# Moving three small softmax tensors to another place among the SBUF declarations of an attention and FFN kernel

### What does this kernel compute?

```python
def attn(x, wq, wk, wv, wo):                 # x: conditioned input [32, 32, 512]
    q, k, v = x @ wq, x @ wk, x @ wv         # 32, 8 and 8 heads of 128
    q = q * cos + rotate_half(q) * sin
    k = k * cos + rotate_half(k) * sin
    scores = einsum('bhtd,bhsd->bhts', q, repeat(k, 4)) / sqrt(128)
    att = softmax(where(tril, scores, -inf))
    return (att @ repeat(v, 4)) @ wo

x = x + attn(cond(x, weights, itok), wq, wk, wv, wo)
x = x + ffn(cond(x, weights2, itok), qweight, weight_scale, bias)   # fp8-rounded input, weights
```

### What does the change do?

The three tensors are no longer declared among those that live for the whole kernel, ahead of `ones_r`, but among those of the steady stage, between `o_lo` and `w_sum`. No instruction, no wait and no shape differs.

```diff
         col = sb("col", [P, 12])
-        s_max, s_sum, s_rec = (sb(n, [P, TPU * REP]) for n in ("s_max", "s_sum", "s_rec"))
         ones_r = sb("ones_r", [BIAS_ROWS, P], F32R)
 ...
                 o_lo = sb("o_lo", [P, TPU, REP * P], F32R, steady)
+                s_max = sb("s_max", [P, TPU * REP], F32, steady)
+                s_sum = sb("s_sum", [P, TPU * REP], F32, steady)
+                s_rec = sb("s_rec", [P, TPU * REP], F32, steady)
                 w_sum = sb("w_sum", [P, 4, 2, HD], F32, steady)
```

### Where does the old version spend its time?

How to read it: one execution, slowest core, us unless ns; L and a number is a source line. 1 busy time by engine, 2 the same in 40 slices (tenths; PEclk the granted TensorE clock), 3 DMA queues, 4 the chain that set the end, 5 groups by cost and what they waited for, 6 DMA issues and landing times.

```text
span 542.2 us, 9239 instructions
## 1 busy us (share of the span) xinstructions
PE 507.3 (94%) x3150; PEld 404.4 (75%) x3150; DVE 424.2 (78%) x660; ACT 251.1 (46%) x477; POOL 311.7 (57%) x310
## 2 busy tenths in 40 slices
PE   8997999849999999999999999999999999799990
PEld 6885888638888878887887888788878887588530
DVE  5455677696787978797879787977978788785797
ACT  3434256256364636463655346443736453223424
POOL 1247568869748774876578568856884754200002
PEclk9999999978999999999999999999999999999995
DMA  8317311302041022104010401040220015000004
GB/s 258 132 40 251 117 40 39 118 1 58 5 153 56 3 70 87 58 0 136 19 58 0 155 0 58 0 155 2 73 80 19 2 24 178 0 2 1 0 0 155
DMA packets 32644, 35.27 MB, mean 65 GB/s; under 512 B 2251, under 2 KB 22859, under 8 KB 32620
## 3 DMA queue, kind: packets, MB, share of 16 engines
q1 hardware_dynamic: 32620, 34.96, 19.8%
HBM read 28.66 MB, written 6.29 MB: 64 GB/s over the span
## 4 chain that ended last, share of the span: by engine, by line
PE 38%; POOL 29%; issue 23%; DVE 6%; DMA 2%; ACT 1%; POOLq 1%; SPq 0%; DVEq 0%; ACTq 0%
POOL q_rot L383 9%; POOL wq_lo L369 8%; PE bank L719 8%; PE bank L720 8%; PE bank L721 8%; POOL wo_lo L378 5%; DMA values<-v_st 2%; PE bank L691 2%; PE bank L692 1%; PE bank L693 1%; PE bank L784 1%; POOL w_sum L359 1%; POOL w_sum L362 1%; PE bank L842 1%; PE bank L662 1%
## 5 line engine op out<-in xcount | busy, mean ns | idle before, releaser
L383 POOL TENSOR_TENSOR q_rot<-q_rot,q_swap 128x512 f32<-128x512 f32 x64 | 88.1, 1377 | 57.2 <-DVE q_swap L1044 57.2
L719 PE MATMUL bank<-wo_hi,o_hi 128*128 128x512 f32 x256 | 101.9, 398 | 3.9 <-issue 3.5
L721 PE MATMUL bank<-wo_hi,o_lo 128*128 128x512 f32 x256 | 99.9, 390 | 0.0
L720 PE MATMUL bank<-wo_lo,o_hi 128*128 128x512 f32 x256 | 99.7, 390 | 0.0
L511 ACT ACTIVATE q_swap<-bank 64x512 f32<-64x512 f32 x80 | 47.7, 596 | 82.2 <-PE bank L721 35.3
L1092 DVE TENSOR_TENSOR xacc<-xacc,bank 128x512 f32<-128x512 f32 x64 | 43.6, 682 | 36.7 <-PE bank L721 36.6
L528 ACT ACTIVATE o_hi<-bank 128x512 fp32r<-128x512 f32 x64 | 33.1, 603 | 69.3 <-PE bank L784 69.3
L1044 DVE TENSOR_TENSOR q_swap<-q_swap,cst 128x512 f32<-128x512 f32 x80 | 62.4, 780 | 0.0
L719 PEld LDWEIGHTS bank<-wo_hi,o_hi 128*128 128x128 f32 x256 | 48.0, 188 | 17.7 <-issue 5.4
L721 PEld LDWEIGHTS bank<-wo_hi,o_lo 128*128 128x128 f32 x256 | 48.0, 188 | 10.4
L720 PEld LDWEIGHTS bank<-wo_lo,o_hi 128*128 128x128 f32 x256 | 48.1, 188 | 9.4
(11 more groups left out here) (161 smaller groups left out, 1091.5 us busy)
## 6 DMA issues: line engine op xcount, KB each, us to landing
raw_q<-in_L_attn_wq SPq DMA_DIRECT2D x16, 512.0 KB, 4.0
raw_o<-in_L_attn_wo SPq DMA_DIRECT2D x8, 1024.0 KB, 7.6
v_st<-values SPq DMA_DIRECT2D x16, 256.0 KB, 4.5
xacc<-in_x SPq DMA_DIRECT2D x4, 512.0 KB, 6.9
raw_k<-in_L_attn_wk SPq DMA_DIRECT2D x8, 256.0 KB, 4.3
values<-v_st SPq DMA_DIRECT2D x8, 256.0 KB, 2.0
out<-xacc SPq DMA_DIRECT2D x8, 256.0 KB, 2.0
raw_o<-in_L_attn_wv SPq DMA_DIRECT2D x1, 1024.0 KB, 7.5
```

What stands on the lines that cost most here:

```text
L383: pool.tensor_tensor(item_out(h, k), item_out(h, k), q_swap[(h + k) % 2][:], ALU.add).then_inc(rope_done, 1)
L719: pe.matmul(dst, l_hi, r_hi, start=(i == 0), stop=False)
L720: pe.matmul(dst, l_hi, r_lo, start=False, stop=False)
L721: mm = pe.matmul(dst, l_lo, r_hi, start=False, stop=(i == n - 1))
```

### What were the times without the change?

| | |
|---|---|
| median of 3 runs | 546.25 us (544.28 to 549.24) |
| the profiled execution, its own time | 544.28 us |
| its span in the trace | 542.2 us |
| PE (TensorE matmul) busy | 507.3 us (94% of the span) |
| DVE (VectorE) busy | 424.2 us (78%) |
| POOL (GpSimd) busy | 311.7 us (57%) |
| ACT (ScalarE) busy | 251.1 us (46%) |
| mean granted TensorE clock | 0.977 of full speed |

### What happened to the run time?

The kernel now needs 0.7% more time.

| | before | after |
|---|---|---|
| median of 20 runs | 545.52 us | 549.91 us |
| ratio after to before | | 1.007, 95% interval 1.005 to 1.0091 |
| span of the profiled execution | 542.2 us | 549.4 us |
| PE (matmul) busy | 507.3 us | 515.3 us |
| mean granted TensorE clock of that execution | 0.977 | 0.972 |

The change made the kernel 0.7% slower, about 4.4 us: a small difference, but clear of the scatter.

A forecast was written before the change was run, and what follows sets the result against it. TensorE was taken to bound the stage that uses the three tensors. No term was seen, so the sum was 0 us and 546.25 plus 0 gave 546.0 us, with a range of 542 to 550.

The forecast's parts named there:

- the sum: Whole kernel: no term was seen, so 0 us, and 546.25 plus 0 is about 546 us.
- TensorE bounds the steady stage: Stage using the three tensors: TensorE busy 99.74 and 99.79 of each 100 us, VectorE with 14 us to spare.
- The place of the three small tensors costs nothing: Instructions writing the three tensors: 686, 677 and 243 ns, like other 128x512 operations, so their place costs nothing.
- The move shifts inputs and `o_hi`/`o_lo` by 192 bytes against the weights, and this has no price: Matmuls: moving data `t_hi` (moves) takes 389 ns, `wo_lo` (stays) 390, so the shift adds no term.
- Strongest way to end slower: Matmuls reading a moved tensor: lost alignment or operands meeting, 8 ns on 1,824, 15 us, 561 us; slower by over 1%: 0.1.

### Why was the prediction wrong?

The forecast was no change: 546.0 us in a range of 542 to 550, with 0.8 for within 1%. The measured 549.91 us lies in the range and within 1%, but the kernel is 0.7% slower (1.005 to 1.0091) where the sum said 0. That it falls just inside the range is owed to the scatter that the range was made of, not to the sum.

- *TensorE bounds the steady stage, so only longer matmuls or a late VectorE can cost time.* Right. TensorE was busy for 99.7% there and then for all of it, and the loss there is in its matmuls.
- *The place of the three small tensors costs nothing.* Right. Their writers took 686, 677 and 244 ns after 686, 677 and 243, and with all other tensors put back and these three left in their new place, matmuls started every 226.6 ns in the steady stage, as before the change.
- *The move shifts inputs and `o_hi`/`o_lo` by 192 bytes against the weights, and this has no price, since a group with moved and one with unmoved moving data take 389 and 390 ns.* This is the step that failed. Both groups were of the kernel before, where every operand lay at the same address modulo 256, so they could say nothing about a kernel in which they don't. The move made the stationary and the moving operand of the same matmul lie 64 or 192 bytes apart modulo 256, and the time from the start of one matmul to the start of the next rose from 226.6 ns to 233.2 in the output projections (stationary `o_hi`, `o_lo`, moving `wo_hi`, `wo_lo`) and to 228.8 in the query products (stationary `wq_*`, moving `hT_*`, `t_*`).
- *Strongest way to end slower: two operands that meet in one part of the memory, 8 ns on 1,824 matmuls, 15 us.* It was right that addresses could slow the matmuls; the size and the picture were not. Matmuls pay when their operands start apart modulo 256 and not when they start alike, with 6.6 or 2.2 ns, and of what they pay in the steady stage a good half was absorbed.

**The main cause**, shown by six kernels that altered nothing but addresses: in unbroken runs a matmul here costs more when stationary and moving operand do not start at the same address modulo 256. The change put `o_hi`, `o_lo` and the inputs 192 bytes lower and left the weights, which made the projections 6.6 ns and the products 2.2 ns dearer on the engine that bounds the kernel.

| stationary minus moving address, modulo 256 | start to start | seen in |
|---|---|---|
| 0 | 226.6 to 226.8 ns | before; all operands moved by 64 bytes alike; weights moved by 256 |
| 64 | 233.2 to 233.5 ns | projections after the change, and with `o_hi`, `o_lo` alone moved up by 64; value matmuls that have `o_hi`, `o_lo` as moving operand, with these moved up by 192 |
| 128 | 232.1 to 233.3 ns | products and projections with a distance of 128 |
| 192 | 228.8 to 229.6 ns | products after the change, and projections with `o_hi`, `o_lo` alone moved up by 192; value matmuls as above, with `o_hi`, `o_lo` moved up by 64 |

It is no matter of an operand's own alignment: moving all operands by 64 bytes alike left the time at a ratio of 0.9998 (0.9969 to 1.0026). The page "SBUF — State Buffer" of the Trainium skill, under "SBUF: two separate sides", says that TensorE never waits on anyone for SBUF, and in its table of paths it gives TensorE a second, independent read port for weight loads. Taken to cover TensorE's own two reads as well, that would leave no part to where the two operands lie; the trace disagrees, with 6.6 ns per matmul, and the measurement decides. That the two reads of TensorE hinder each other would fit, but the runs show the price and its dependence on the distance, not the mechanism.

Two things the table leaves out. The price has an aftermath: after the change, 24 value matmuls whose operands lie alike follow 48 whose operands lie 64 apart, and their first ten intervals are 230.9 ns on average, their last ten 226.7. And in an unbroken run the moving operand of one matmul lies as far from the weights of the next, which load while it runs (their load is recorded some 3 ns after its start), as from its own. Which of the two pairs counts was not tried. Where products pass into projections the two differ: with `o_hi`, `o_lo` alone moved up by 64 all 13 passages took 225 to 227 ns, though the next weights lay 64 apart from the data being read. That speaks for a matmul's own pair, but with such an aftermath it does not show it.

**How much of it arrives.** One key/value head is two half steps, with 84 products and 96 projections: 84 x 2.2 + 96 x 6.6 ns = 0.82 us more. From its first key matmul to that of the next head a head took 51.53 us before the change (252.90 to 304.43) and 51.84 after it (255.31 to 307.15): 0.31 us. The missing 0.5 us is accounted for by a wait of TensorE for VectorE's addition of a projection, 0.5 us once per head before (2.0 us in four waits from 200 to 411 us) and gone after, since later projections give VectorE time. With `o_hi` and `o_lo` alone moved up by 192 bytes the surcharge is 0.2 us a head and all of it vanishes in that wait (51.53 us, 252.83 to 304.36); moved up by 64 bytes, 0.17 of 0.65 us arrive. From the second to the last half step the change costs 2.6 us. The opening has 96 value matmuls with `wo_hi`, `wo_lo` as moving operand (they hold value weights there), at 233.3 instead of about 227.5 ns, some 0.55 us. Together about 3.2 us of the 4.4.

**What stays open.** The rest goes with the granted clock. In the profiled execution after the change TensorE stood at 1.2 GHz for about 6.8 us near 480 us (mean clock 0.69 from 474 to 485 us), and the part from the start of the last half step to the end took 113.7 us instead of 110.3. From 474 to 485 us the clock was 1.00 in the traces of the three kernels without a distance (before, all others put back, all moved alike), and that part took 110.3 us in each; it was 0.84 or 0.69, and the part 112.0 to 113.8 us, in the five with one. But that is one trace of each kernel, and in one of the five (`o_hi`, `o_lo` moved up by 192) the time over all runs was that of before. All runs together are less clear: the mean clock over the spans was 0.9766 in 29 runs of before, taken with the experiments, and 0.9748 in 37 runs after the change, and either kernel had runs from 0.969 to 0.983. Where both had a clock of 0.972, their mean spans were 545.2 and 548.8 us (6 and 19 runs), 3.6 us apart, which is near the 3.2 us of the matmuls; the difference of the medians is 4.4. So by this estimate some 1 us comes with a clock that is lowered somewhat more often. What lowers it, and whether the addresses have a part in it, stays open. Open too are some 0.6 us of the 1.2 by which the profiled execution after the change was later at the second half step; with all other tensors put back it was later there by 2.2 us, so that part varies without any distance.

### What carries over to other kernels?

Where TensorE is the bound and every matmul brings a new stationary operand, as here, moving any tensor in SBUF can change its matmuls: keep stationary and moving operands at equal addresses modulo 256, here by padding what is moved to a multiple of 256 bytes. A surcharge that fits into a wait costs nothing: with `o_hi` and `o_lo` alone moved up by 192 bytes it was 0.2 us per head, and the time stayed at a ratio of 0.9999. When an address-only change shifts the time, read start-to-start times of long unbroken runs of matmuls from the timeline: 10 ns of resolution over 47 intervals gives 0.2 ns, far finer than the scatter of whole runs. And rows of one layout are no evidence on another: groups of the same kernel that agree show only that they share the layout.

### What did the runs show of the hardware that was not expected?

- For 128x128 by 128x512 fp32 matmuls with a new stationary operand each time, the start-to-start time at full clock depends on stationary minus moving address modulo 256: 226.6 to 226.8 ns at 0, 233.2 to 233.5 at 64, 232.1 to 233.3 at 128, 228.8 to 229.6 at 192. It is not symmetric, and a shift of the weights by 256 bytes costs nothing. Finer steps than 64 bytes weren't tried.
- The price belongs to the distance of operands, not to either: shifting both by 64 bytes costs nothing (ratio 0.9998, interval 0.9969 to 1.0026).
- Behind a run of matmuls whose operands lie 64 apart, matmuls whose operands lie alike need about ten starts to come back to 226.7 ns (230.9 on average meanwhile).
- VectorE's small reductions and reciprocals took the same 686, 677 and 243 to 244 ns in both places.
